# Block 2: helper steps one per unit, layer norms divided anew, and another order within a unit

## The edit

The tables give nearly one helper step to each unit. The convolution goes tile by tile (`ag0a` to `ag0`), the second MLP product in two pieces each. The values' own projection (`v0`, `v1`) moves to the start of its batch, and the steps of the MLP lag by two batches where they lagged by one; so there are two `post` buffers. The output of the attention is scaled by the reciprocal sums in its transposed form, and is no longer turned back and forth. The norms of `last` are applied by GpSimd, that of `next` by VectorE together with its factors. All evacuations of the lower half are VectorE's. The two batches at each end stand outside the loop.

```diff
 BESIDE = {
-    0: (["ln1_stats0"], []), 1: ([], ["ln1_stats1"]), 3: (["ln1_relu0"], ["ln1_relu1"]), 4: ([], ["h1t0"]),
-    5: (["h1t1"], ["x1b"]), 6: (["g0"], ["g1", "or0", "gsplit", "or1"]), 7: ([], ["ot0"]),
-    8: (["ot1"], ["wo0", "gmid"]), 10: (["wo1"], ["ln2_stats0", "ln2_stats1"]), 11: (["ag0a"], []),
-    12: (["ag0"], ["ln2_apply0"]), 13: ([], ["ag1a", "ln2_apply1", "ag1"]), 15: (["lng_stats0"], ["x2t0"]),
-    16: (["lng_stats1", "x2t1"], ["w10"]), 17: (["w11"], ["lng_apply0", "lng_apply1"]), 18: ([], ["w12"]),
-    19: (["w13"], ["lng_relu", "keep"]), 20: (["gelu"], []), 21: (["w20"], ["w21"]),
-    22: (["x1t0"], ["x1t1", "ln3_stats0"]), 23: (["q0"], ["q1", "qstack"]), 24: (["v0"], ["ln3_stats1", "v1"]),
-    25: (["k0"], ["k1", "kstack"]), 27: ([], ["ln3_apply0"]), 28: (["ln3_apply1"], []),
+    0: (["v0"], ["v1", "ln1_stats0"]), 1: ([], ["ln1_stats1"]), 2: (["x2t0"], ["x2t1", "ln1_mv"]), 3: ([], ["w10", "ln1_nmr"]),
+    4: ([], ["w11", "ln1_relu0"]), 5: ([], ["w12", "ln1_relu1"]), 6: (["h1t0"], ["w13"]), 7: (["h1t1"], ["g0", "gelu"]),
+    8: ([], ["g1"]), 9: ([], ["gsplit"]), 10: ([], ["w20a", "rden"]), 11: ([], ["w20", "gmid"]), 12: ([], ["w21a"]),
+    13: (["w21"], ["ag0a", "x1b"]), 14: ([], ["ag0b", "ln3_stats0"]), 15: ([], ["ag0c", "ln3_stats1"]),
+    16: ([], ["ag0", "ln3_mv", "ln3_apply"]), 17: (["rt0"], ["rt1"]), 18: ([], ["ag1a", "lng_stats0"]), 19: ([], ["ag1b"]),
+    20: ([], ["ag1c"]), 21: ([], ["ag1"]), 22: ([], ["lng_stats1", "lng_mv", "wo0"]), 23: ([], ["wo1", "lng_apply0"]),
+    24: ([], ["lng_apply1"]), 25: ([], ["lng_relu", "keep"]), 26: (["x1t0"], ["x1t1", "ln2_stats0"]), 27: ([], ["q0", "ln2_stats1"]),
+    28: ([], ["q1", "qstack", "ln2_mv", "ln2_apply"]), 29: ([], ["k0"]), 30: ([], ["k1", "kstack"]), 31: ([], []),
 }
...
-AV_AT = (10, 12)
-
-LO_BY_SCALAR = (1, 9, 12, 14, 23, 25, 26, 27, 28, 29, 30, 31)
-COPY_AT = 12
+AV_AT = 10
+COPY_AT = AV_AT + QU
```

The norms, and the attention's output on GpSimd and TensorE:

```diff
+        def apply_pool(c, n, k, rows_, done):
+            L = ln[c]
+            hold(L["rstd_done"], n * 2 + k + 1)
+            nc.gpsimd.tensor_tensor(rows_, rows_, bc(L["mv"][:, :, 0], D), ALU.subtract).then_inc(done, 1)
+            hold(done, n * 2 + 1)
+            nc.gpsimd.tensor_tensor(rows_, rows_, bc(L["rstd"][:, :], D), ALU.mult).then_inc(done, 1)
...
+        def apply_affine(n, half):
...
+                ins = nc.vector.scalar_tensor_tensor(out=gf[:, t, :], in0=gf[:, t, :], scalar=L["mv"][:, t, 0:1],
+                                                     in1=vecs["g1"][:, :], op0=ALU.subtract, op1=ALU.mult)
...
+                ins = nc.vector.scalar_tensor_tensor(out=gf[:, t, :], in0=gf[:, t, :], scalar=L["rstd"][:, t:t + 1],
+                                                     in1=vecs["be1"][:, :], op0=ALU.mult, op1=ALU.add)
...
+                if s == "rden":
+                    hold(rden_done, n * 1 + 1)
+                    nc.gpsimd.tensor_copy(rdenx[:, :].rearrange("p (u d) -> p u d", d=HD), bc(rden[:, :], HD))\
+                        .then_inc(rdenx_done, 1)
...
-                if s in ("or0", "or1"):
+                if s in ("rt0", "rt1"):
                     if k == 0:
-                        pe.wait_ge(oT_done, (n + 1) * (T // QT))
-                    ins = P2.turn(oT, k, False, bank)
-                if s in ("ot0", "ot1"):
-                    ins = P2.turn(post, k, True, bank)
+                        pe.wait_ge(rdenx_done, n * 1 + 1)
+                    for q in range(HT):
+                        t = HT * k + q
+                        ins = nc.tensor.transpose(bank[:, P * q:P * (q + 1)], rdenx[:, P * t:P * (t + 1)], ident[:, :])
```

The order within a unit, on VectorE and on TensorE:

```diff
                 for u in range(UNITS):
                     low_unit(bt, u)
+                    if bk != 0 or u >= 2:
+                        evac_lo(*late(bt, u, 2))
                     aside(0, u)
-                    if (bk != 0 or u >= 2) and late(0, u, 2)[1] not in LO_BY_SCALAR:
-                        evac_lo(*late(bt, u, 2))
                     aside(1, u)
...
                     if u % 2 == 0:
                         scores_pair(bt, u, par)
-                    aside(0, u)
                     if bk != 0 or u >= 2:
                         transpose_unit(*late(bt, u, 2))
-                    for half, at in enumerate(AV_AT):
-                        found = quarters(u, at)
-                        if found and not (found[1] and bk == 0):
-                            q, ago = found
-                            values_half(bt - ago, q, par if ago == 0 else 1 - par, half)
+                    aside(0, u)
+                    ago, q, j = quarter_at(u, AV_AT)
+                    if j % 2 == 1 and not (ago and bk == 0):
+                        for key_tile in (j - 1, j):
+                            values_step(bt - ago, q, (par + ago) % 2, key_tile, value("v1") if bk != 0 else None)
                     aside(1, u)
```

More of the change, by code:

```diff
@@ L181, in prep_buffers @@
     res_done = sem("res_done")
+    gT = sb("gT", [P, N], F32)
     return dict(zip(PREP_NAMES, (
@@ L297, in statistics, with moments @@
             L = ln[c]
-            i = n * 2 + k
             for t in range(HT * half, HT * (half + 1)):
                 ins = nc.vector.bn_stats(L["stats"][:, t, :], src[:, t, :])
[L301 to L306, removed]
+            if half == 1:
+                ins.then_inc(L["stats_done"], 1)
+        def moments(c, n, k):
+            L = ln[c]
+            i = n * 2 + k
             hold_dve(L["stats_done"], i + 1)
@@ L310, in statistics, with apply @@
             ins.then_inc(L["mv_done"], 1)
-        def apply(c, n, k, rows_, half, done):
+            hold_dve(L["mv_done"], i + 1)
+            nc.vector.tensor_scalar(L["ve"][:, :], L["mv"][:, :, 1], EPS, None, ALU.add).then_inc(L["ve_done"], 1)
+        def apply(c, n, k, rows_, done):
             L = ln[c]
[L314 to L319, removed]
+            hold_dve(L["rstd_done"], n * 2 + k + 1)
+            for t in range(T):
+                ins = nc.vector.tensor_scalar(rows_[:, t, :], rows_[:, t, :], L["mv"][:, t, 0:1], L["rstd"][:, t:t + 1],
+                                              ALU.subtract, ALU.mult)
+            ins.then_inc(done, 2)
+        def apply_affine(n, half):
+            L = ln["next"]
+            tiles = range(HT * half, HT * (half + 1))
+            hold_dve(L["rstd_done"], n * 2 + 2)
+            for t in tiles:
+                ins = nc.vector.scalar_tensor_tensor(out=gf[:, t, :], in0=gf[:, t, :], scalar=L["mv"][:, t, 0:1],
+                                                     in1=vecs["g1"][:, :], op0=ALU.subtract, op1=ALU.mult)
+            ins.then_inc(lng_applied, 1)
+            hold_dve(lng_applied, n * 2 + half + 1)
+            for t in tiles:
+                ins = nc.vector.scalar_tensor_tensor(out=gf[:, t, :], in0=gf[:, t, :], scalar=L["rstd"][:, t:t + 1],
+                                                     in1=vecs["be1"][:, :], op0=ALU.mult, op1=ALU.add)
+            ins.then_inc(lng_affine, 1)
         def dve_step(s, n, value):
@@ L345, in dve_step @@
                 statistics("next", n, 1, gf, k)
+            if s == "lng_mv":
+                hold_dve(h1_done, n * 2 + 2)
+                moments("next", n, 1)
             if s in ("lng_apply0", "lng_apply1"):
[L347 to L352, removed]
+                apply_affine(n, k)
             if s == "lng_relu":
@@ L397, in pe_step @@
                 nc.tensor.sem_inc(held_pe, 1)
[L398 to L403, removed]
+            if s[:2] == "ag":
+                ins = convolve(HT * int(s[2]) + "abcd".index(s[3:] or "d"))
             if s in ("h1t0", "h1t1"):
@@ L532, in lists @@
                 steps = [s for u in range(T) for half in AUX1_LAST[u] for s in half] + TAIL1
-                banked = [s for s in steps if (s in BANKED and s not in POST2)
+                banked = [s for s in steps if (s in BANKED and lag_of(s) < 1)
                           or s in ("pw0", "pw1", "norm", "last", "nd", "ot0", "ot1", "fo0", "fo1")]
@@ L1230, in block2 @@
         PER = len(BANKED)
-        POST = [s for u in sorted(BESIDE) for half in BESIDE[u] for s in half if s in POST2]
-        def beside(bk):
-            keep = lambda s: not (bk == 0 and s in POST2) and not (bk == B - 1 and s not in POST2)
-            table = {u: [[s for s in half if keep(s)] for half in BESIDE.get(u, ([], []))] for u in range(UNITS)}
-            order = [s for u in range(UNITS) for half in table[u] for s in half if s in BANKED]
-            return table, order
-        def base(bt):
-            return 0 if isinstance(bt, int) and bt == 0 else bt * PER - PER // 2
+        LAGS = [[s for s in BANKED if lag_of(s) == lag] for lag in (-1, 0, 1, 2)]
@@ new lines, in block2, with beside, value @@
+        NEXT, SAME, SOON, LATE = (len(steps) for steps in LAGS)
+        def beside(bt, bk):
+            if bk == B - 1:
+                table = {u: BESIDE_LAST.get(u, ([], [])) for u in range(UNITS)}
+            else:
```

(58 more changed lines are left out.)

318 lines of the change are left out of this document (158 added, 160 removed), and 6 rows, old and new, of the table BESIDE_LAST.

## What the kernel has to compute

```python
h = relu(layernorm(x))
xp = L_norm @ h;  g = relu(layernorm(xp @ Wc + bc, g1, be1));  x1 = g + h
q, k, v = x1 @ Wq, x1 @ Wk, x1 @ Wv                       # 4 heads of 32
o = softmax(where(adj > 0, q @ k.T / sqrt(32), -1e9)) @ v
x2 = layernorm(x1 + o @ Wo + bo, g2, be2)
m = gelu(x2 @ W1 + b1) @ W2 + b2
out = x + layernorm(x2 + m, g3, be3)
```

## The kernel as it stood

| what | value |
|---|---|
| time, median of three (lowest to highest) | 1382.93 us (1378.59 to 1384.38) |
| profiled execution: time, span | 1381.81 us, 1380.0 us |
| TensorE matmul busy | 1173.2 us (85%) |
| VectorE busy | 885.4 us (64%) |
| ScalarE busy | 826.5 us (60%) |
| GpSimd busy | 406.7 us (29%) |
| mask passes of block 2, first and last start | 442.7 and 1313.7 us |
| copies of swapped halves into `qswap`, issue to landing | 3.4 us |

### Its profile

One profiled execution on the slowest core, in us unless ns is written; L12 is line 12 of the kernel. 1 busy time (PEld: TensorE's weight loads), 2 busy tenths in 40 slices (PEclk: granted clock), 3 DMA queues, 4 the chain that ended last, 5 costly groups with the idle time before them and its releaser, 6 DMA issues.

```text
span 1380.0 us, 28320 instructions
## 1 busy us (share of the span) xinstructions
PE 1173.2 (85%) x10162; PEld 763.8 (55%) x10162; DVE 885.4 (64%) x2074; ACT 826.5 (60%) x1468; POOL 406.7 (29%) x404
## 2 busy tenths in 40 slices
PE   4699999999984888899899798888889889988853
PEld 2455555555662555665566475565566557554532
DVE  5776767767743575676776567667666667666632
ACT  3444554445412658668758757957766885785731
POOL 3333333333320210342332232323234223222121
PEclk9899999999996999999999999999999999999976
DMA  6001101110002002002002101200200210210011
GB/s 191 16 1 32 31 0 30 30 30 18 14 16 69 2 16 54 2 16 67 19 2 70 34 1 47 55 2 28 75 2 1 70 32 2 54 32 1 17 31 31
DMA packets 65231, 42.84 MB, mean 31 GB/s; under 512 B 2256, under 2 KB 62032, under 8 KB 65104
## 3 DMA queue, kind: packets, MB, share of 16 engines
q1 hardware_dynamic: 65104, 41.17, 10.8%
HBM read 22.28 MB, written 12.58 MB: 25 GB/s over the span
## 4 chain that ended last, share of the span: by engine, by line
PE 40%; ACT 12%; DVE 8%; issue 6%; POOL 2%; DMA 0%; DVEq 0%; ACTq 0%; SPq 0%; POOLq 0%
PE banks L1661 10%; PE banks L1650 7%; PE banks L383 6%; PE banks L1676 5%; ACT prob L1431 4%; PE banks L371 3%; DVE prob L1563 3%; PE banks L1634 3%; PE banks L1626 2%; PE banks L415 2%; PE banks L364 2%; ACT h1x L268 1%; ACT pt L1452 1%; ACT pt L1441 1%; ACT hid L1426 1%
## 5 line engine op out<-in xcount | busy, mean ns | idle before, releaser
L1563 DVE CUSTOM_DVE_ANT_0 prob<-banks,off 128x1024 f32<-128x1024 f32 x256 | 310.3, 1218 | 191.8 <-PE banks L1650 188.9
L1431 ACT ACTIVATE prob<-prob,ntop 128x1024 f32<-128x1024 f32 x256 | 294.4, 1150 | 27.9 <-DVE ntop L1563 20.7
L1661 PE MATMUL banks<-ident,prob 128*128 128x128 f32 x2048 | 278.7, 280 | 30.1 <-ACT pt L1441 22.8
L1661 PEld LDWEIGHTS banks<-ident,prob 128*128 128x128 f32 x2048 | 230.0, 143 | 129.2 <-issue 93.9
L1452 ACT ACTIVATE pt<-banks 128x512 f32<-128x512 f32 x256 | 153.2, 598 | 83.9 <-PE banks L1661 82.1
L1650 PE MATMUL banks<-qk 32*128 32x512 f32 x512 | 148.8, 658 | 42.1 <-DVE ntop L1563 28.1
L1650 PE MATMUL banks<-kswap,qswap 32*128 32x512 f32 x512 | 148.8, 658 | 0.0
L760 ACT ACTIVATE prob<-banks,nmax 128x1024 f32<-128x1024 f32 x64 | 71.3, 1113 | 122.9 <-DVE nmax L882 122.8
L1068 PE MATMUL banks<-hT 128*128 128x512 f32 x256 | 127.1, 620 | 6.3 <-ACT prob L760 4.8
L1572 DVE COPY pt<-banks 128x512 f32<-128x512 f32 x160 | 109.7, 686 | 30.7 <-PE banks L1661 30.6
L1676 PE MATMUL banks<-pt,vrow 128*32 128x256 f32 x2048 | 125.9, 387 | 0.7 <-issue 0.7
(11 more groups left out here) (152 smaller groups left out, 1716.2 us busy)
## 6 DMA issues: line engine op xcount, KB each, us to landing
xin<-in_x SPq DMA_DIRECT2D x8, 512.0 KB, 4.5
pt<-in_adj SPq DMA_DIRECT2D x8, 512.0 KB, 10.5
after_block<-xn SPq DMA_DIRECT2D x8, 512.0 KB, 3.5
h1x<-after_block SPq DMA_DIRECT2D x8, 512.0 KB, 4.1
x_of_two_batches<-h1x SPq DMA_DIRECT2D x8, 512.0 KB, 3.2
qswap<-qk SPq DMA_DIRECT2D x16, 256.0 KB, 3.4
hid<-x_of_two_batches SPq DMA_DIRECT2D x8, 512.0 KB, 5.5
hid<-after_block SPq DMA_DIRECT2D x8, 512.0 KB, 4.0
```

Source lines behind the costliest of these rows:

```text
L1431: nc.scalar.activation(prob[:, u % SLOTS, :], prob[:, u % SLOTS, :], ACT.Exp, bias=ntop[:, u:u + 1], scale=-1.0, accum_out=den[:, par, u:u ...
L1563: nc.vector.tensor_tensor_reduce(prob[:, u % SLOTS, :], scores[u % 2], off[:, u // H, :], 1.0, 3.0e38, ALU.add, ALU.min, ntop[:, u:u + 1]) ...
L1661: ins = nc.tensor.transpose(banks[:, BANK_T + half, P * q:P * (q + 1)], prob[:, u % SLOTS, P * t:P * (t + 1)], ident[:, :])
```

## On the chip

New time over old: 1.0442, so slower.

| | before | after |
|---|---|---|
| time, median of four runs | 1380.8 us | 1439.8 us |
| ratio, with its 95% interval | | 1.0442 (1.0385 to 1.0499) |
| span of the profiled execution | 1380.0 us | 1437.7 us |
| TensorE matmul busy | 1173.2 us | 1191.8 us |
| VectorE, ScalarE, GpSimd busy | 885.4, 826.5, 406.7 us | 923.0, 779.4, 420.2 us |

The loss lies between the first and the last mask pass: 871 us became 928 us. The stages ahead of and behind it are as long as they were. Of the 57.7 us more in the span, TensorE is busy for 18.6 us, and the other 39.1 us are new idle time.

A forecast was written before the change was run, and what follows sets the result against it. TensorE was taken as the bound, not tightly: half of 12 us of holes plus 1.3 us of work, less 1.5 us of stall, gives about 6 us per batch, 45 us in all; 1383 - 45 = 1338 us, range 1302 to 1378.

The forecast's parts named there:

- 45 us of closed holes: Second block: a batch falls by about 6 us, which over seven and a half batches is 45 us.
- Neither sets the end: Second block: VectorE grows from 75 to about 80 us per batch, under TensorE's 97, so neither move to VectorE or GpSimd matters.
- Half of the 12 us of holes goes: Second block: spreading the steps closes half of TensorE's about 12 us of holes per batch.
- needed by the very next unit: Old GELU place: the next unit needs its result, so TensorE stands still through its 1.92 us and its table loads.
- three units before its reader: New GELU place: it comes three units ahead of the step that reads it; no separate size given.
- Late keys, 1 to 2 us per batch: Batch start: keys finish in unit 30 of 32, their swap copy takes 3.4 us; 1 to 2 us of stall per batch.
- The way to the other side: Late keys and fuller VectorE queue stall scores 5 us per batch more than reckoned; about 1390 us; slower has chance 0.07.
- Bursts as the cause of VectorE's waits: Second block: VectorE waits 50.8 us in 300 for scores because bursts stand before them in TensorE's order.
- Two transposes less (1.3 us): Attention output: two of four transposes removed, with their round trips about 1.3 us of TensorE per batch.
- bursts cut for nothing: Convolution goes one tile at a time, values two key tiles at a time; the sum held no cost for this.

## Afterwards

### Why the prediction was wrong

The prediction was 1338 us, from 45 us of closed holes. The main cause of the measured 1439.8 us is idle time of TensorE at two places of a batch. In units 22 to 25 the passes of the norm for `next` stand on VectorE with other VectorE work and all four evacuations, and VectorE has no slack there: TensorE stands still for 3.21 us and then 1.32 us. In unit 9 of the five batches that have a GELU it stands still for 3.48 us, because the exponential that it needs is queued on ScalarE behind the GELU and its table loads (4.5 us), and the work behind this hole runs at half clock. With three quarters of the norm's passes left out the kernel took 1414.6 us. With the GELU moved from an odd to an even unit as well it took 1400.5 us, 39 of the 59 us less, and 36 us of that came back in these very units.

Those 39 us are an upper bound for the places. The norm's run leaves work out that the kernel before does as well: VectorE had 4.2 us of this norm per batch before and has 4.6 us now. From the mask pass of unit 22 to that of unit 26 are 14.3 us before, 16.2 us after on average, and 13.0 us with the passes cut. That stretch back at 14.3 us would be worth about 14 us over seven batches, by this estimate, and not 23. No run moved the passes to another place with all their work kept. What is shown is that VectorE was the bound there, not that the norm's new form is dearer than the old one.

Point by point:

- **"Neither sets the end" (VectorE at about 80 us per batch under TensorE's 97).** This is the step that failed. The sizes were right: VectorE's busy time in the sixth batch is 79.35 us. But they are sums over a batch, and the engines are coupled unit by unit: scores of a pair wait for both mask passes of the pair before, and those wait for what stands ahead of them in VectorE's order. In four units VectorE was full, and its slack in the other 28 was of no use: 4.5 us of TensorE's time went there in each batch.
- **"Half of the 12 us of holes goes".** They grew, from 11.1 to 18.3 us in the sixth batch. The three holes named above are 8.0 us of the 18.3. All others together went only from 11.1 to 10.3 us: waits like that of 1.58 us for a mask pass went, and others came, such as 1.67 us for the transposed reciprocal sums. So spreading the steps closed next to nothing, even apart from the new holes.
- **The GELU "needed by the very next unit", and "three units before its reader".** The old place was cheap: TensorE waited 1.24 us there, less than the GELU alone takes, since 32 products of the values filled the rest. At the new place the reader was looked at, and not the exponential queued behind the GELU. In unit 7 that exponential is needed within about one unit (3.48 us of waiting); in the even unit the hole was 1.5 us.
- **Late keys, 1 to 2 us per batch.** The mechanism was there and the size about right: 1.16 to 3.13 us at the start of each batch. With the keys two units earlier the kernel took 1436.8 us, but other waits came in its place. The way to the other side that the prediction named (late keys and a fuller VectorE, about 1390 us) had VectorE's queue in it, but let a batch grow by 1 us; batches 3 to 7 grew by 7.7 us on average.
- **Bursts as the cause of VectorE's waits.** VectorE's wait for scores was in large part a wait for a TensorE that was at work. Cutting the bursts couldn't shorten that work.
- **Two transposes less (1.3 us), and bursts cut for nothing.** The transposes are gone, and TensorE is still busy for 1.3 us more per batch. Part of this is the clock behind the long holes (0.9 us on the values of the sixth batch). The rest is a price that the prediction left out, that of cutting the runs: in the kernel with the norm cut and the GELU moved, whose clock is that of the kernel before, the 2048 products of the values keep TensorE busy for 138.9 us where it was 125.9, and the convolution for 95.6 us where it was 89.8. Together that is 18.8 us, more than the about 10 us that the transposes save in eight batches. The ends of products are modelled in the profile; from start to start a run of 16 takes 1.00 us and one of 32 takes 1.86 us, so 64 pairs of short runs cost at least 9 us. With the values back in the longer runs the kernel took 1454.0 us, but at a lower clock, so that time doesn't measure this price.
- **Left out: the last batch.** The MLP now lags by two batches, so the eighth batch carries two of them and took 113.5 us where it took 96.6. What the second batch has less in return brought 0.7 us.
- **Left out altogether: the clock.** TensorE was at the lower level for 56.9 us between the first and the last mask pass, where it was 29.8 before. With four evacuations back on ScalarE the stretch was 1.3 us shorter per batch, but the lower level rose to 87.6 us and the kernel took 1447.9 us. That the clock took the gain is argued from these times; no run holds it fixed.

Of the last 20 us, between 1400.5 and 1380.9 us, the profiles show the place: 2 us lie in the first seven batches, 15 in the eighth, and 5 behind the last mask pass, less 2 us by an earlier start. No run gave the MLP its old lag back, so how much of the 15 us that lag costs stays open.

### What to carry to other kernels

When engines hand work to each other every few microseconds, compare their loads over a few units and not over a batch: an engine at 64% can be the bound of four units and set the time. Before a long instruction on any engine is moved, ask what is queued behind it and when that is needed, not only when its own result is. Count also what a longer lag adds to the last batch, and what a run of products costs when it is cut. A hole in TensorE's work costs its length and, where the clock falls behind it, about 1.6 us more (0.7 on the transposes and 0.9 on the values in unit 9); so one hole of 3.2 us with slow work behind it can be dearer than two that add up to 4.5.

### What the runs showed of the hardware

The same hole does not always cost the same. After 3.48 us of waiting in unit 9, eight transposes took 1.79 us and 16 products 1.94 us (usual: 1.06 and 1.07). After 3.21 us in unit 24, eight took 1.06 us, but 1.94 us in one batch of six; with only the GELU moved, which took the hole in unit 9 away, the hole in unit 24 was still 3.21 us and eight took 1.82 or 1.94 us behind it in four batches of six. After 3.19 us two units on, with four evacuations moved, eight took 1.90 us.

Edits to other engines' work moved the granted clock over 560 to 1200 us: 0.98 in the kernel after, 0.95 with four evacuations moved to ScalarE, 0.99 with the norm cut and the GELU moved. This is the size of the effects that such edits are meant to have. The same kernel varies, too: one of the four executions of the kernel after had a clock of 0.938 and took 1448.7 us, the other three had 0.952 to 0.954 and took 1437.6 to 1440.1.

One run of 32 products of the values took 1.93 us, one of 16 took 1.07 us, at full clock.
